# Block-diagonal 64-channel products run as four 64x64 tiles in a four-layer fp32 kernel

### What is the reference?

```python
x = x + L0(gn(x))   # 3x3 windowed attention, 8 heads
x = x + L1(gn(x))   # per core: a 64x64 matrix times the 64 x 1024 image
x = x + L2(gn(x))   # see below
x = x + L3(gn(x))   # per expert: conv 1x3 (64 -> 8), then conv 3x1 (8 -> 64); weighted sum
# L1: P by three steps of P = -0.5 P + 1.5 P^3 Sigma_N (16x16 blocks of channel covariance);
#     out = sigmoid(w) * P x + (1 - sigmoid(w)) * (y / scale) * x
# L2:
x_norm = layernorm(x_flat)                    # over 64 channels, for each of 1024 positions
y = mamba(chunks of 16 channels)              # scan over 1024 positions, 16 states
ts = y * cos + rotate_every_two(y) * sin
xm = layernorm(ts + skip * chunks + skip * x_flat)
out = xm @ proj_w.T + proj_b
```

### Which lines change?

Products with a block-diagonal matrix are made of four products with the 64x64 block: two row groups of TensorE (operand partitions 0 to 63 and 64 to 127) times two column groups (result partitions), each over 256 columns. A column group gets quarters of both row groups, so that a result lies in two PSUM banks with halves and quarters of the positions exchanged; the next product of the pair exchanges them back. This holds for the product with L1's matrix, for centring and variance of both layer norms, and for both convolutions. Each part of the first convolution computes two more rows of the image (320 columns); for them `xp` gets a halo row on either side, written by ScalarE. The first layer norm has an additional centring in the old order, which VectorE reads. `kept_x` fills two banks; the statistics read them with two instructions. The projection of `pre` moves from the scan loop to where two filler products were. Fillers after the first norm's products go from 4 and 11 to 2 and 7.

```diff
+        QUARTER = SPAN // 2
+        BK_KEPT = (0, 2)
+        kept_banks = PS[:, 0:4, :].rearrange("p (j two) n -> p j two n", two=2)[:, :, 0, 0:QUARTER]
+        def quarter(h, j):
+            return slice(h * SPAN + j * QUARTER, h * SPAN + (j + 1) * QUARTER)
...
         def own_dve(eng, i, src, dst, kept=None):
-            dve_link(eng, V.bn_stats(stO[:, :], src))
-            dve_link(eng, V.bn_aggr(mvO[:, :], stO[:, :]))
+            for n, part in enumerate(src):
+                ins = V.bn_stats(stO[:, n, :], part)
+            dve_link(eng, ins)
+            dve_link(eng, V.bn_aggr(mvO[:, :], stO[:, 0:len(src), :]))
...
             eng.wait_ge(gn_rstd, i + 1)
-            dve_link(eng, V.scalar_tensor_tensor(gbO[:, :], gmO[:, 0:1], -1.0, gaO[:, :], ALU.mult, ALU.mult))
+            V.scalar_tensor_tensor(gbO[:, :], gmO[:, 0:1], -1.0, gaO[:, :], ALU.mult, ALU.mult).then_inc(gbO_ready, 1)
+            eng.wait_ge(gbO_ready, i - 1)
...
         def kept_x(h):
-            E.matmul(PS[64 * h:64 * h + 64, 0, :], K["ident"][:, 0:C], x[:, 0, h * SPAN:(h + 1) * SPAN],
-                     start=True, stop=False)
+            for j in range(2):
+                E.matmul(PS[64 * h:64 * h + 64, BK_KEPT[j], 0:QUARTER], K["ident"][:, 0:C], x[:, 0, quarter(h, j)],
+                         start=True, stop=False)
...
                 else:
-                    keep_warm(2, 2)
+                    keep_warm(2, BK_Z)
...
                 else:
-                    keep_warm(3, 2)
+                    keep_warm(3, BK_Z)
             eng.wait_ge(xg_ready[1], 1)
             eng.wait_ge(mg_ready, 1)
-            for h in range(HALVES):
-                r = slice(64 * h, 64 * h + 64)
-                ins = E.matmul(PS[r, 0, :], mg[r, :], xg[r, :], start=False, stop=True)
+            for j in range(2):
+                r = slice(64 * j, 64 * j + 64)
+                for h in range(HALVES):
+                    ins = E.matmul(PS[64 * h:64 * h + 64, BK_KEPT[j], 0:QUARTER], mg[r, :],
+                                   xg[r, h * QUARTER:(h + 1) * QUARTER], start=False, stop=True,
+                                   tile_position=(64 * j, 64 * h))
             ins.then_inc(ap_ps, 1)
...
-            for h in range(HALVES):
-                ins = G.tensor_scalar(xg[64 * h:64 * h + 64, :], x[0:C, 0, h * SPAN:(h + 1) * SPAN], ga[0:C, 0:1],
-                                      gbs[0:C, :], ALU.mult, ALU.add)
+            for j in range(2):
+                ins = G.tensor_scalar(xg[64 * j:64 * j + 64, :].rearrange("c (h n) -> c h n", h=HALVES),
+                                      x[0:C, 0, :].rearrange("c (h j n) -> c h j n", h=HALVES, j=2)[:, :, j, :],
+                                      ga[0:C, 0:1], gbs[0:C, :], ALU.mult, ALU.add)
             ins.then_inc(xg_ready[1], 1)
...
-        BK_LC, BK_PJ, BK_IDLE = 6, 7, 2
...
-        xp = sb2("xp", [P, H // 2, WP])
-        hp = sb2("hp", [P, H // 2, W])
+        PART = H // 4
+        xp = sb2("xp", [P, H // 2 + 2, WP])
+        hp = sb2("hp", [P, HALVES, PART + 2, W])
...
-        def norm_pe(eng, i, a, bank):
-            E.matmul(PS[:, bank, :], K["centre"], a, start=True, stop=True).then_inc(lc_ps[i], 1)
-            keep_warm(4, BK_Y)
-            eng.wait_ge(lsq_ready[i], 1)
-            E.matmul(PS[:, bank + 1, :], K["chavg"], lsq[:, i, :], start=True, stop=True).then_inc(lv_ps[i], 1)
+        def halved(a):
+            return a[:, :].rearrange("p (h n) -> p h n", h=2)
+        def centred(a, bank, start, stop):
+            for j in range(2):
+                for h in range(HALVES):
+                    ins = E.matmul(PS[rows(j), bank + h, 0:QUARTER], K["centre"][rows(h), rows(h)],
+                                   a[rows(h), j * QUARTER:(j + 1) * QUARTER], start=start, stop=stop,
+                                   tile_position=(C * h, C * j), skip_group_check=True)
+            return ins
+        def variance(i, bank):
+            for h in range(HALVES):
+                for j in range(2):
+                    ins = E.matmul(PS[rows(h), bank + j, 0:QUARTER], K["chavg"][rows(j), rows(j)],
+                                   lsq[rows(j), i, h * QUARTER:(h + 1) * QUARTER], start=True, stop=True,
+                                   tile_position=(C * j, C * h))
+            return ins
...
-            S.activation(lsq[:, i, :], PS[:, bank, :], ACT.Square).then_inc(lsq_ready[i], 1)
+            S.activation(lsq[:, i, :].rearrange("p (h n) -> p h n", h=2), PS[:, bank:bank + 2, 0:QUARTER],
+                         ACT.Square).then_inc(lsq_ready[i], 1)
...
             eng.wait_ge(xg_ready[2], 1)
-            norm_pe(eng, 0, xgo[:, :], 1)
-            keep_warm(11, BK_Y)
+            centred(xgo, 1, True, True).then_inc(lc_ps[0], 1)
+            keep_warm(2, 7)
+            eng.wait_ge(lsq_ready[0], 1)
+            variance(0, 3).then_inc(lv_ps[0], 1)
+            E.matmul(PS[:, 0, :], K["centre"], xgo[:, :], start=True, stop=True).then_inc(lc_ps[0], 1)
+            keep_warm(7, 7)
...
                 if n == NS - 2:
                     eng.wait_ge(pre_ready, 1)
                     eng.wait_ge(scan_done, NS - 1)
-                    E.matmul(PS[:, BK_LC, :], K["centre"], pre[:, :], start=True, stop=False)
-                    E.matmul(PS[:, BK_PJ, :], wpjc[:, :], pre[:, :], start=True, stop=False)
+                    centred(pre, BK_LC, True, False)
                 y_sum(eng, n)
...
-            keep_warm(2, BK_IDLE)
+            E.matmul(PS[:, BK_PJ, :], wpjc[:, :], pre[:, :], start=True, stop=False)
             eng.wait_ge(mix_ready, 1)
-            E.matmul(PS[:, BK_LC, :], K["centre"], mix[:, :], start=False, stop=False)
+            centred(mix, BK_LC, False, False)
             eng.wait_ge(mix_ready, 2)
-            E.matmul(PS[:, BK_LC, :], K["centre"], rot[:, :], start=False, stop=True).then_inc(lc_ps[1], 1)
+            centred(rot, BK_LC, False, True).then_inc(lc_ps[1], 1)
             E.matmul(PS[:, BK_PJ, :], wpjc[:, :], mix[:, :], start=False, stop=False)
             eng.wait_ge(lsq_ready[1], 1)
-            E.matmul(PS[:, 3, :], K["chavg"], lsq[:, 1, :], start=True, stop=True).then_inc(lv_ps[1], 1)
+            variance(1, BK_LV).then_inc(lv_ps[1], 1)
             E.matmul(PS[:, BK_PJ, :], wpjc[:, :], rot[:, :], start=False, stop=True).then_inc(pj_ps, 1)
             keep_warm(14, BK_IDLE)
...
+            eng.wait_ge(gbO_ready, 2)
+            eng.wait_ge(pads3, 1)
+            for h in range(HALVES):
+                row = 0 if h == 0 else SPAN - W
+                ins = S.activation(xp[rows(h), (H // 2 + 1) * (1 - h), 1:1 + W], xo[rows(1 - h), row:row + W], ACT.Identity,
+                                   bias=gbO[rows(1 - h), 0:1], scale=gaO[rows(1 - h), 0:1])
+            ins.then_inc(halo_ready, 1)
             eng.wait_ge(c1_ps, 1)
-            S.activation(hp[:, :, :], PS[:, 0, :].rearrange("p (r w) -> p r w", w=W), ACT.Copy).then_inc(c1_ready, 1)
+            S.activation(hp[:, :, :, :].rearrange("p h r w -> p h (r w)"), PS[:, 0:2, 0:(PART + 2) * W],
+                         ACT.Copy).then_inc(c1_ready, 1)
...
             eng.wait_ge(ap_ps, 1)
-            own_dve(eng, 2, PS[:, 0, :], (xgo[:, :], xo[:, :]), xo_ready)
+            own_dve(eng, 2, [PS[:, k, 0:QUARTER] for k in BK_KEPT], (xgo[:, :], xo[:, :]), xo_ready)
...
-            dve_link(eng, V.tensor_tensor(lxn[:, :], PS[:, 1, :], lrs[:, 0, :], ALU.mult))
+            eng.wait_ge(lc_ps[0], 2)
+            dve_link(eng, V.tensor_tensor(lxn[:, :], PS[:, 0, :], lrs[:, 0, :], ALU.mult))
...
-            own_dve(eng, 3, xo[:, :], (xp[:, :, 1:1 + W], xo[:, :].rearrange("p (r w) -> p r w", w=W)))
+            own_dve(eng, 3, [xo[:, :]], (xp[:, 1:1 + H // 2, 1:1 + W], xo[:, :].rearrange("p (r w) -> p r w", w=W)))
             eng.wait_ge(c2_ps, 1)
-            V.tensor_tensor(xo[:, :], xo[:, :], PS[:, 1, :], ALU.add).then_inc(x4_done, 1)
+            V.tensor_tensor(halved(xo), halved(xo), PS[:, BK_LV:BK_LV + 2, 0:QUARTER], ALU.add).then_inc(x4_done, 1)
...
+            G.memset(xp[:, 0, 1:1 + W], 0.0)
+            G.memset(xp[:, H // 2 + 1, 1:1 + W], 0.0)
...
             eng.wait_ge(xg_ready[3], 1)
+            eng.wait_ge(halo_ready, 1)
             for k in range(3):
-                ins = E.matmul(PS[:, 0, :], w3i[:, k, :, :], xp[:, :, k:k + W], start=(k == 0), stop=(k == 2))
+                for j in range(2):
+                    for h in range(HALVES):
+                        ins = E.matmul(PS[rows(j), h, 0:(PART + 2) * W], w3i[rows(h), k, h, :],
+                                       xp[rows(h), PART * j:PART * j + PART + 2, k:k + W], start=(k == 0), stop=(k == 2),
+                                       tile_position=(C * h, C * j))
             ins.then_inc(c1_ps, 1)
             keep_warm(3, BK_IDLE)
             eng.wait_ge(c1_ready, 1)
-            half_rows = H // 2
-            E.matmul(PS[:, 1, :], w3o[:, 1, :, :], hp[:, :, :], start=True, stop=False)
```

(41 more changed lines are left out.)

### Where does the old version spend its time?

One profiled execution on the slowest core, in us unless ns is written; L12 is line 12 of the kernel. 1 busy time (PEld: TensorE's weight loads), 2 busy tenths in 40 slices (PEclk: granted clock), 3 DMA queues, 4 the chain that ended last, 5 costly groups with the idle time before them and its releaser, 6 DMA issues. The chain is left out here.

```text
span 206.5 us, 3095 instructions; the slowest of 8 cores (202.7 to 206.5 us)
## 1 busy us (share of the span) xinstructions
PE 171.9 (83%) x1204; PEld 73.7 (36%) x1204; DVE 145.0 (70%) x224; ACT 87.0 (42%) x166; POOL 85.7 (41%) x58
## 2 busy tenths in 40 slices
PE   1979898999999698898999999495656567989992
PEld 0433452111212115683343443263332334424340
DVE  2783976898989969776412399939999999941701
ACT  2002482533464205441242986647764747503110
POOL 1000079999972027120005508458767666400000
PEclk9997999999999999999999999969999999999999
DMA  8890000000000000000200013100000000000001
GB/s 205 245 286 21 3 0 5 0 5 0 0 3 0 3 0 0 3 0 5 79 24 0 0 38 91 27 0 0 0 0 0 3 0 2 0 0 0 0 0 51
DMA packets 2478, 5.67 MB, mean 27 GB/s; under 512 B 416, under 2 KB 672, under 8 KB 2464
## 3 DMA queue, kind: packets, MB, share of 16 engines
q1 hardware_dynamic: 2384, 5.35, 9.2%
q10 hardware_dynamic: 80, 0.13, 0.2%
HBM read 4.43 MB, written 0.26 MB: 23 GB/s over the span
## 5 line engine op out<-in xcount | busy, mean ns | idle before, releaser
L1646 POOL TENSOR_TENSOR hc<-hS,cs 128x1024 f32<-128x1024 f32 x15 | 35.2, 2353 | 16.8 <-DVE hS L1637 8.0
L698 POOL TENSOR_TENSOR uS<-eS,vS 128x1024 f32<-128x1024 f32 x14 | 27.1, 1975 | 26.1 <-DVE uS L969 26.1
L1637 DVE TENSOR_TENSOR_SCAN hS<-da,PS 128x1024 f32<-128x1024 f32 x16 | 36.6, 2286 | 1.8 <-ACT da L1569 0.4
L1463 PE MATMUL PS<-cst,hc 128*128 128x128 f32 x104 | 15.1, 290 | 15.3 <-POOL hc L1646 15.3
L979 DVE TENSOR_TENSOR on<-PS,rden 128x1024 f32<-128x1024 f32 x16 | 19.5, 1220 | 8.7 <-PE PS L893 5.4
L1576 ACT ACTIVATE cs<-PS 128x1024 f32<-128x1024 f32 x15 | 15.3, 1023 | 18.3 <-PE PS L1457 18.3
L1629 DVE TENSOR_TENSOR PS<-dtu,PS 128x1024 f32<-128x1024 f32 x16 | 19.4, 1211 | 3.6 <-PE PS L1442 3.5
L775 ACT ACTIVATE tmp<-PS,shift 128x128 f32<-128x128 f32 x28 | 8.0, 369 | 28.5 <-PE PS L916 28.5
L1463 PEld LDWEIGHTS PS<-cst,hc 128*128 128x128 f32 x104 | 12.2, 147 | 21.3 <-POOL hc L1646 20.7
L988 DVE STREAM_TRANSPOSE oT<-on 128x1024 f32<-128x1024 f32 x16 | 19.6, 1233 | 0.0
L893 PE MATMUL PS<-uS,tapsM 64*32 64x512 f32 x256 | 17.5, 601 | 1.2 <-PE PS L893 1.2
(11 more groups left out here) (308 smaller groups left out, 258.7 us busy)
## 6 DMA issues: line engine op xcount, KB each, us to landing
x<-in_x SPq DMA_DIRECT2D x3, 512.0 KB, 5.4
x<-in_x SPq DMA_DIRECT2D x2, 256.0 KB, 7.7
cst<-in_consts SPq DMA_DIRECT2D x1, 512.0 KB, 10.6
rope<-in_rope SPq DMA_DIRECT2D x1, 512.0 KB, 4.1
pb<-in_pack_b SPq DMA_DIRECT2D x1, 414.0 KB, 9.8
taps<-in_band SPq DMA_DIRECT2D x1, 256.0 KB, 9.0
sel<-in_select SPq DMA_DIRECT2D x1, 256.0 KB, 10.5
stack<-xhi SPq DMA_DIRECT2D x4, 64.0 KB, 2.0
```

The costliest lines, as they stand in the source:

```text
L698: G.tensor_tensor(*weighted(k, hh), ALU.mult).then_inc(u_pool, 1)
L1463: ins = E.matmul(PS[:, BK_Y + i // 4, (i % 4) * P:(i % 4 + 1) * P], a[:, i * P:(i + 1) * P], K["ident"], is_transpose=True, start=(first a ...
L1637: V.tensor_tensor_scan(hS[:, n % RING, :], da[:, n % RING, :], banks(b_bank(n)), 0.0, ALU.mult, ALU.add).then_inc(scan_done, 1)
L1646: G.tensor_tensor(hc[:, n % HC_RING, :], hS[:, n % RING, :], cs[:, n % CS_RING, :], ALU.mult).then_inc(hc_done, 1)
```

### How long did it take before?

| what | value |
|---|---|
| time, median of 3 (lowest to highest) | 208.04 us (207.72 to 209.83) |
| the profiled execution: its own time | 208.28 us |
| its span, the slowest core (all cores) | 206.5 us (202.7 to 206.5) |
| granted TensorE clock, mean of the core (all cores) | 0.982 (0.982 to 1.000) |
| busy: PE, DVE, ACT, POOL | 171.9, 145.0, 87.0, 85.7 us |

### What was expected?

Where the change acts, the core was taken to wait for one short TensorE product at a time. Savings of 4.4 us less 1.1 for eleven four-tile products gave 3.3 us: 204.7 us, between 203.0 and 206.5.

### Did it help?

The edit saved 2.8% of the run time.

| | before | after |
|---|---|---|
| time, median (lowest to highest) | 207.88 us (207.50 to 209.83), 4 runs | 202.18 us (201.43 to 202.32), 4 runs |
| ratio after/before, 95% interval | | 0.972 (0.969 to 0.976) |
| the profiled execution: its own time | see above | 201.43 us |
| its span, the slowest core (all cores) | see above | 199.6 us (198.5 to 199.6) |
| granted TensorE clock, mean of the core (all cores) | see above | 0.991 (0.990 to 0.998) |

What follows compares the result with a forecast made beforehand.

Steps and rivals of the forecast that it cites:

- Four 64x64 tiles at once, half the columns: Attention, norm and convolution products: quartered forms stream 256 columns on four tiles at once, giving about 0.43 us per product.
- The loop keeps its length, since VectorE sets its pace: Scan loop: VectorE sets the pace, so moving the summand's projection out of it was given no gain in the sum.
- 0.1 us of extra cost to each four-tile product: All eleven four-tile products: about 0.1 us added to each, as for eight-record 64x32 groups, taking back 1.1 us together.
- The second norm gives 0.86 less that charge, 0.66, as the added projection fills waiting time: Second norm: last centring and variance give 0.86 us before tile cost; the moved projection fills the wait for the rotated part.
- Halo rows hidden under VectorE's normalization: Before the first convolution: ScalarE should finish the two halo rows as VectorE finishes normalizing; no cost in the sum.
- The way to the other side: From the last norm on: fewer fillers halve TensorE's clock, products cost about 5.5 us more, 210 us; no separate chance given.

### Why the gain was under-forecast

The forecast was 204.7 us, 3.3 us less than before; 202.2 us were measured, 5.7 less. The main cause of the measured gain is what was foreseen, cheaper short products that other engines wait for: in the stretches with changed products the traces give 3.3 us. With the convolutions alone changed the kernel took 206.31 us, 1.6 less. The forecast left its range by the scan loop, 1.4 us that it held for fixed, and by 0.7 us at the start of the program that the change isn't known to have caused.

- **Four 64x64 tiles at once, half the columns: right.** The attention product and the norm products fell from about 1.1 to 0.66 us each.
- **The loop keeps its length, since VectorE sets its pace: wrong, and the largest miss.** It fell from 58.4 to 57.0 us. Fourteen of the fifteen steps from scan to scan are equally long in both kernels, most of them at VectorE's pace of 3.50 us, but ahead of state 4 VectorE waits for a chain that begins with the last DMA copies to `stack`. In the kernel before, a 16 KB instruction transfer ran amid these copies (125.7 to 129.1 us on the 8 cores); after, it starts at 119.7 to 121.2. The change adds 32 TensorE instructions ahead of the loop. The kernel before with as many added, by nineteen one-column products in place of three fillers, had the transfer at 120.5 to 123.0 us and a loop of 57.7 us, 56.9 on the core whose clock stayed at full speed; it took 206.23 us, 1.7 less than the kernel before. The kernel after with 224 more instructions at its start had the transfer back amid the copies and a loop of 58.6 us. On all cores at full clock the loop is 58.25 us in the median with the transfer amid the copies and 56.90 with it ahead of them. So the loop's 1.4 us come from how many instructions the change has, not from what they compute.
- **0.1 us of extra cost to each four-tile product: too much where they follow one another.** From the first convolution's start to VectorE's last sum the trace shrank by 2.3 us; the forecast had 2.3 before that charge and 1.7 after it. The charge came from groups of eight 64x32 tiles with 512 columns; 64x64 tiles behind one another show none. There is a cost where full products and tiles alternate: a full product takes 1.06 us instead of 0.86.
- **The second norm gives 0.86 less that charge, 0.66, as the added projection fills waiting time: half of it.** It gave 0.31. The projection moved out of the loop doesn't fit into the wait for the rotated part: the last centring starts 3.44 us after the output projection instead of 3.22. The next full projection holds TensorE when the variance's operand is ready, 0.26 us of delay. With both moved behind the small products the centring came 0.5 us earlier, but VectorE then waited for the last projection, and the stretch was 7.14 us against 7.22.
- **Halo rows hidden under VectorE's normalization: wrong.** ScalarE takes 0.83 us for them, VectorE 0.55, and the first convolution starts 0.4 us later. That the changed stretches gave the forecast 3.3 us is luck: the charge took off 0.8 us too much (0.6 in the convolutions, 0.2 up to the first norm), while the second norm gave 0.35 less than forecast and the halo rows cost 0.4 that wasn't in the sum.
- **The rest.** 0.74 us lie ahead of the attention product, where the code differs only in how x is put into PSUM, by four products instead of two. In profiled executions of three kernels with the same code there this stretch took 98.44, 97.40 and 97.99 us, so a difference of that size isn't assigned to the change. It has arisen by the first reduction of the attention on VectorE, at 17.5 us against 16.8; from there to the attention product it is 80.9 us in every kernel. Three cores of the kernel before had half clock for 3.4 us near 14 to 16 us, none of the kernel after. The last few tenths weren't traced to a cause.
- **The way to the other side,** a clock at half from the second norm on because there are fewer fillers, didn't occur: in the kernel after it fell on no core between 140 us and VectorE's last sum.

### What carries over to other kernels?

A block-diagonal product that another engine waits for gave back here, as four quarter tiles, the time of half its columns, but price what surrounds it as well: a full product between tile groups, and each small row that must be made for the halves to become independent. Before you take a loop's length as fixed, look for the one iteration that isn't at the common pace and at what it waited for; if that is a DMA, see which other transfers run beside it. A change in instruction count alone was worth more than 1 us here, so a control that adds only instructions belongs beside a change of this size.

### What did the runs show of the hardware?

- TensorE's instruction stream arrives in 16 KB transfers on a DMA queue of its own (q8 in the profile), each 0.9 to 1.5 us long. There are 9 of them in the kernel before, for 2,408 recorded products and weight loads, and 10 in the kernel after, for 2,548; their place depends on the number of instructions executed. 32 instructions more moved the one in the loop by about 5 us; in the other kernel 224 more at the very start moved it from 119.7 to 121.2 us to 125.7 to 127.8 us. The Trainium skill, "Runtime: NRT & Kernel Launch", section "Instruction fetch mechanics", says that instructions are refilled in blocks of 16 KiB, 256 of them, and calls the cost of a boundary mostly hidden. The size and both shifts agree (224 is 32 short of a block), the cost only in part: the profile puts no wait of TensorE down to the transfer itself, but of the 64 KB copies that ran beside one the slowest landed after 3.0 to 3.7 us instead of 2.0, and the loop was 1.4 us longer for it. In the kernel after such a copy is there too (2.9 to 3.6 us), among the first parts of x, which aren't the last to be awaited.
- Two ScalarE operations of 64 x 32 elements took 410 ns each, where VectorE did 128 x 512 in 550.
- The granted clock fell to half for 3.4 us in the loop, from 130 to 132 us on, on six of the eight cores of the kernel after; in the other profiled executions that was so on one to seven cores, on one alone of a kernel with the same code up to the loop's end. On the two cores of the kernel after without it the loop took 56.9 us, on the six with it 57.0 to 57.7.
